# State outputs of a Mamba block issued as pairs of an even and an odd head

### What is the reference?

```python
def step(h, inp):
    dt_t, x_t, B_t, C_t = inp
    dA = jnp.exp(dt_t * A)
    h = h * dA[:, :, None, None] + dt_t[:, :, None, None] * x_t[..., None] * B_t[:, None, None, :]
    y = jnp.einsum('bhpn,bn->bhp', h, C_t)
    return (h, y)
...
h = jnp.einsum('bsh,hi->bsi', residuals, up_w)
h = jnp.square(jax.nn.relu(h))
shared_out = jnp.einsum('bsi,ih->bsh', h, down_w)
```

### What does the change do?

The loop over heads goes in steps of two. TensorE waits for both M of a pair, issues the first product of both heads, then the second product of both, and then the downward products that stood behind either head. The projection of dt comes behind the first pair.

```diff
-                for hd in range(NH):
-                    pe.wait_ge(s["M_ready"], NH * b + hd + 1)
-                    m = L[:, hd % RING, :]
-                    cols = slice(hd * HD, (hd + 1) * HD)
-                    lo, at = (hd % 2) * HD, (hd // 2 % 2) * SEQ
-                    yb = pY[hd // 4]
-                    pe.matmul(yb[lo:lo + HD, at:at + SEQ], xdt[:, 0, cols], m[:, 0:SEQ], start=True, stop=False)
-                    pe.matmul(yb[lo:lo + HD, at + P:at + SEQ], xdt[:, 1, cols], m[:, SEQ:SB], start=False, stop=True)\
-                        .then_inc(s["y_ps"], 1)
-                    more = 1 if last else BETWEEN[hd]
+                for hd in range(0, NH, 2):
+                    pe.wait_ge(s["M_ready"], NH * b + hd + 2)
+                    heads = []
+                    for e in (hd, hd + 1):
+                        lo, at = (e % 2) * HD, (e // 2 % 2) * SEQ
+                        heads.append((pY[e // 4][lo:lo + HD, at:at + SEQ], L[:, e % RING, :],
+                                      slice(e * HD, (e + 1) * HD)))
+                    for yb, m, cols in heads:
+                        pe.matmul(yb, xdt[:, 0, cols], m[:, 0:SEQ], start=True, stop=False)
+                    for yb, m, cols in heads:
+                        pe.matmul(yb[:, P:], xdt[:, 1, cols], m[:, SEQ:SB], start=False, stop=True)\
+                            .then_inc(s["y_ps"], 1)
+                    more = 2 if last else BETWEEN[hd] + BETWEEN[hd + 1]
                     for half, f in downs[n:n + more]:
                         ffn_down(half, f)
                     n += more
-                    if hd == 1 and not last:
+                    if hd == 0 and not last:
                         project_dt(i)
```

### What does the profiler show before the change?

One profiled execution on the slowest core, in us unless ns is written; L12 is line 12 of the kernel. 1 busy time (PEld: TensorE's weight loads), 2 busy tenths in 40 slices (PEclk: granted clock), 3 DMA queues, 4 the chain that ended last, 5 costly groups with the idle time before them and its releaser, 6 DMA issues.

```text
span 336.3 us, 5055 instructions
## 1 busy us (share of the span) xinstructions
PE 297.8 (89%) x1758; PEld 253.5 (75%) x1758; DVE 247.1 (73%) x603; ACT 150.4 (45%) x283; POOL 152.7 (45%) x181
## 2 busy tenths in 40 slices
PE   1999999999999999994985639699999999999990
PEld 1887668876788767882554429599999999999990
DVE  3278964878567884769688939959897887979730
ACT  1763527346165443473015513345564665556400
POOL 5435240331464216467003482417883846645252
PEclk9999999999999999998699567879999999999997
DMA  7949503000050000401000020536564767653032
GB/s 254 363 164 392 210 1 129 0 0 0 0 189 0 0 0 25 163 25 38 2 0 13 22 68 1 172 104 174 185 181 146 185 179 227 193 182 37 1 40 34
DMA packets 14039, 34.45 MB, mean 102 GB/s; under 512 B 1665, under 2 KB 9665, under 8 KB 11969
## 3 DMA queue, kind: packets, MB, share of 16 engines
q1 hardware_dynamic: 10176, 29.41, 24.5%
q0 software_dynamic: 3712, 4.72, 8.6%
q10 hardware_dynamic: 128, 0.03, 0.1%
HBM read 28.89 MB, written 5.28 MB: 102 GB/s over the span
## 4 chain that ended last, share of the span: by engine, by line
PE 61%; DVE 17%; ACT 5%; POOL 4%; issue 4%; DMA 4%; SPq 2%; ACTq 1%; POOLq 0%; DVEq 0%
PE bank L825 22%; PE bank L1105 14%; PE bank L927 9%; PE bank L988 6%; DVE dense L1249 5%; DMA x<-in_x 3%; PE bank L1082 2%; PE bank L989 2%; PE bank L1125 2%; ACT dense L667 1%; PE bank L1135 1%; DVE hs_lo_all L1533 1%; SPq L324 1%; POOL out L554 1%; POOL keep L418 1%
## 5 line engine op out<-in xcount | busy, mean ns | idle before, releaser
L554 POOL DMA_INDIRECT out<-eo,slot x24 | 36.7, 1528 | 44.2 <-DVE eo L1537 36.4
L779 ACT ACTIVATE hs_all<-bank 128x288 f32<-128x288 f32 x64 | 26.4, 413 | 32.9 <-PE bank L825 32.9
L825 PE MATMUL bank<-xT_hi,w_hi 128*128 128x288 f32 x128 | 39.7, 310 | 1.0 <-DVE xT_lo L1525 1.0
L927 PE MATMUL bank<-keep 128*128 128x256 f32 x128 | 39.8, 428 | 0.0
L825 PE MATMUL bank<-xT_hi,w_lo 128*128 128x288 f32 x128 | 39.0, 304 | 0.0
L825 PE MATMUL bank<-xT_lo,w_hi 128*128 128x288 f32 x128 | 38.6, 302 | 0.0
L544 POOL DMA_INDIRECT xg<-xf_s,slot x24 | 29.0, 1208 | 15.4 <-issue 6.6
L1105 PE MATMUL bank<-hs_hi_all,w_hi 128*128 128x288 f32 x112 | 35.7, 319 | 0.0
L1105 PE MATMUL bank<-hs_lo_all,w_hi 128*128 128x288 f32 x112 | 33.9, 303 | 0.0
L1105 PE MATMUL bank<-hs_hi_all,w_lo 128*128 128x288 f32 x112 | 33.9, 303 | 0.0
L825 PE MATMUL bank<-xhT,dense 128*128 128x256 f32 x144 | 33.9, 395 | 0.0
(11 more groups left out here) (224 smaller groups left out, 664.3 us busy)
## 6 DMA issues: line engine op xcount, KB each, us to landing
wraw<-in_w SPq DMA_DIRECT2D x16, 1024.0 KB, 5.6
dense<-da_s SPq DMA_DIRECT2D x8, 512.0 KB, 4.5
dense<-in_in_projT SPq DMA_DIRECT2D x1, 1160.0 KB, 6.5
keep<-in_up SPq DMA_DIRECT2D x1, 1024.0 KB, 8.6
keep<-in_down SPq DMA_DIRECT2D x1, 1024.0 KB, 11.5
xf_s<-xf SPq DMA_DIRECT2D x4, 256.0 KB, 2.1
out<-shn SPq DMA_DIRECT2D x4, 256.0 KB, 2.2
x<-in_x SPq DMA_DIRECT2D x2, 256.0 KB, 5.8
```

Of the source, the lines that this page charges most:

```text
L554: gp.indirect_dma_start(out, bass.IndirectOffsetOnAxis(ap=rows_of(t, c), axis=0), eo[0:SUBS[c], t % 2, c, :], None, compute_op=ALU.add)\
L779: act.activation(hs[:, f, 0:n], pH[f % 3][:, 0:n], ACT.Silu).then_inc(s["hs_ready"], 1)
L825: ins = pe.matmul(out_, l, r, start=(n == 0), stop=(n == len(pairs) - 1))
L927: ins = pe.matmul(pW[half][:, 0:D], tok(u, f, half), wdn[:, f, :], start=(f == 0), stop=(f == KU - 1))
```

### How long did it take before?

| | before |
|---|---|
| median of three runs | 335.97 us (335.48 to 337.0) |
| profiled execution | 338.09 us, span 336.3 us |
| PE busy | 297.8 us (89%) |
| DVE busy | 247.1 us (73%) |
| ACT, POOL busy | 150.4 us (45%), 152.7 us (45%) |
| PE's share of the chain that ended last | 61% |
| of it L927, L988, L989 | 9%, 6%, 2% |

### What happened to the run time?

The edit saved 1.3% of the run time.

| | before | with the pairs |
|---|---|---|
| median, measured side by side | 336.64 us | 332.41 us |
| ratio to before, 95% interval | | 0.9869 [0.9841, 0.9897] |
| the same kernel, measured again on another occasion | 336.83 us | 331.13 us, 0.9839 [0.9795, 0.9883] |
| span of the profiled execution | 336.3 us | 329.5 us |

The change makes the kernel faster by 1.3 to 1.6%, 4 to 6 us. First, the page of the kernel after: busy time by engine, and the chain's shares by engine and line.

A forecast was written before the change was run, and what follows sets the result against it. The prediction took TensorE to bound the state stages, with VectorE's M against the gain; 1.1 us in each of three batches plus 2 in the last made 5.3, to 330.7, shaded to 331.2 us, range 327.5 to 335.5.

The forecast's parts named there:

- the 3.3 us forecast: Batches 0 to 2, state stages: a gain of 1.1 us each, 3 x 1.1 in the sum.
- its 2 us: Last batch: pairs bring head 3 forward, for which VectorE stood waiting 2.57 us; gain taken as 2 us.
- the visits at -1.4 us per batch: TensorE's state stage: halving the changes between 64-column and 128-column work saves four times 0.36, 1.4 us per batch.
- the waits at +2.0: TensorE waiting for the second and sixth M: 0.7 us before the first pair, 1.3 us before the third.
- 0.43 us per pair: Products of even and odd heads, in different PSUM halves, partly overlap: 0.43 us saved of up to 0.64, 1.7 per batch.
- the forecast's own sum for batch 1: Batch 1: 1.4 from visits + 1.7 from overlap - 0.7 - 1.3 for waits = 1.1 us gained.
- the 0.80 of the forecast: TensorE's state stage before the change: a head costs 0.58 + 0.22 = 0.80 us of chain.
- The reading behind the second one: Batch 1, third pair: dt_in, add_Dx(0) and two scans between M4 and M6; M6 near 82.7, TensorE free near 81.4.
- all early M ready: Last batch: all early M are ready and head 0 waits for POOL; part of the case for 2 us.
- Passing the gain on whole: After each stage the chain starts from TensorE's next work, so gains pass on whole: 3 x 1.1 + 2 = 5.3 us.
- The strongest way to the other side: No overlap, waits for M2 and M6 cost 2.0 per batch against 1.4 saved, last batch loses: 338 us; slower given 0.07.

### Why was the prediction right, and which of its steps missed?

The forecast was 331.2 us, within 327.5 to 335.5, and faster; the kernel took 332.41 us (0.9869 of before) and, measured again, 331.13 us (0.9839). Time and direction were right, but the terms of the sum were not: the first three batches gained more than the 3.3 us forecast (4.1 to 4.6 in the traces), the last one less than its 2 us, and the two misses offset each other. That the time came so close is in part luck.

**The cause of the gain is the overlap.** The products of an even and an odd head fill different halves of the PSUM partitions. Issued next to each other they run side by side, so two heads take the 0.87 us of TensorE's time that one took (0.65 for the first products, 0.22 for the second ones). With both heads sent to the same half, and all else of a pair kept, a pair took 1.52 us and the kernel 337.59 us, 1.0018 [0.9988, 1.0048] of before. With the halves put back and the products in the same head-by-head order it took 330.31 us, 0.9826 [0.9797, 0.9854]. The half alone is worth 1.9%. The Trainium skill, "TensorEngine Tiling (Array Packing)", section Key Properties, states that different tiles can load weights and multiply in parallel. The trace agrees, with four 128x256 records in 0.65 us where two took 0.65.

**Fewer visits pay for coarser waits, no more.** A visit is TensorE's change from the 128-column downward products to a head's 64-column products and back; pairs halve the visits, from eight to four per batch. A coarser wait is TensorE waiting for both M of a pair (M is the matrix that VectorE makes for each head) where it waited for one. The forecast priced the visits at -1.4 us per batch and the waits at +2.0. Batch 1, from its first scan to that of batch 2, adds up in steps, each a kernel of its own: 40.29 us before; 42.40 with only the waits of pairs (+2.11); 40.17 with pairs in one half (-2.23); 38.60 with pairs in two halves (-1.57). Grouping brought 2.23 because it also shortened a wait: head 3's output no longer stands behind the downward products of head 2, so VectorE waits 0.19 us for it instead of 1.74, its `add_Dx` and the sixth M come earlier, and TensorE's wait for that M shrinks from 1.27 to 0.40 us. Without these 0.87 the visits brought 1.36, close to the forecast 1.4. The overlap gives that wait back: pairs in two halves arrive earlier and wait 1.34 us again. A price read from the chain for one term holds only beside the other terms. The Trainium skill, "TensorEngine Tiling (Array Packing)", section Key Properties, states that a change of tiling mode drains TensorE. The trace fits it: two downward products cost 1.06 us behind a head, and four cost 1.92 behind a pair, so a further two cost 0.86, which leaves 0.20 per visit ahead of them.

**The overlap was sized too small.** The forecast took 0.43 us per pair, supposing that instructions issued in order would leave only part of the streams together. Measured: 0.65 us per pair (1.52 against 0.87), in either order of the four products, which is the whole of one head's streams. With 0.65 the forecast's own sum for batch 1 gives 2.0 us instead of 1.1; measured were 1.7 (40.29 to 38.60), and the 0.3 between them isn't traced in full. A pair behind a wait costs 0.87 us and not the 0.80 of the forecast, which is 0.14 of it.

**The waits were sized right in batch 1 and carried over wrongly to batch 0.** Forecast: 0.7 us ahead of the first pair and 1.3 us ahead of the third. Trace of batch 1: 0.70 and 1.34. The reading behind the second one left out the fifth M and its two scans, which also stand between the fourth and the sixth M; the time that it gave for the sixth, 82.7 us, was right all the same (82.58). In batch 0, which was forecast to be the same, TensorE waited 1.27 us for the second M.

**The last batch missed most.** The forecast took 2 us, since VectorE stood 2.57 us waiting for head 3 there. With the pairs in the last batch alone the kernel took 336.29 us, 0.9991 [0.996, 1.0022]; with the pairs in the other three alone 330.56 us, 0.9813 [0.9794, 0.9832]. So over all executions that batch is worth at most 1.3 us and perhaps nothing. Two things were left out. First, the forecast had all early M ready there; but TensorE's first product came 5.46 us behind the first scan before (152.74 to 158.20) and 6.82 with the pairs (149.28 to 156.10), released by the second M after 6.09 us of idle time. The timeline of the last batch, first before, then the first and third pair:

```profile
158.20 1.09 PE L988 MATMUL bank<-dense 128*64 128x256 f32 x2 [4.74 <-POOL keep L418]
```

```profile
156.10 1.12 PE L990 MATMUL bank<-dense 128*64 128x256 f32 x4 [6.09 <-DVE dense L1392]
...
164.52 1.00 PE L990 MATMUL bank<-dense 128*64 128x256 f32 x4 [2.24 <-DVE dense L1392]
```

Second, TensorE restarts there at the lower of its two levels (1.2 GHz: granted 0.50 from 156 to 160 us), where a pair's first products take 1.12 us instead of 0.65, and the clock can fall again in this stage: the third pair took 1.00 us behind its 2.24 us of wait. Where the clock came back by 160 us and stayed, the forecast 2 us are there: from the first scan to the last `add_Dx`, two such executions with pairs in the last batch took 17.53 and 17.87 us, and one with single heads there 19.69. In the execution of the change whose clock fell again the same stretch took 19.64. The step that failed is thus the term of 2 us as a sure gain: the pairs bring it when the clock stays up, and the time of the whole kernel doesn't show it. How many executions lose it to the clock, and whether the pairs make that more frequent, stays open; these are four traces.

**Passing the gain on whole.** The forecast passed each batch's gain on to the end of the kernel. That held for batches 1 and 2 (38.60 and 38.67 us against 40.29 and 40.37) and partly for batch 0, which kept 0.75 to 1.19 us. In that batch, with its longer wait for the second M, TensorE reached its next stage only 1.12 us sooner, 15.60 us behind the first scan instead of 16.72 (batch 1: 1.70 sooner, 15.55 instead of 17.25), and in the first profiled execution ScalarE's issue of two DMAs behind it took 1.70 us instead of 1.33.

**The strongest way to the other side did not come.** It supposed no overlap, and 338 us. The kernel with both heads in one half is that case: 337.59 us. The total is near, its terms less so: batches 1 and 2 lost nothing there (40.17 and 40.26 us against 40.29 and 40.37), since the shorter wait for the sixth M made up for what the visits didn't; the loss was in batch 0 and the last batch, 0.58 and 0.47 us.

### What carries over to other kernels?

Two products that fill only 64 output columns should stand next to each other in TensorE's order and fill different halves of the PSUM partitions; here that made two heads cost the time of one, and without the different halves grouping them brought nothing. A group waits for its last input, so price those waits by walking the producing engine's order, batch by batch: here they cost 3.2% when single heads were given the waits of pairs and nothing else. And where TensorE stands idle for microseconds ahead of a stage, grouping its work further may bring nothing in the kernel's time: try the change there by itself, and compare executions at the same granted clock.

### What did the runs show of the hardware?

- The overlap is complete for fp32, where each product is two records: a pair takes 0.87 us of chain in two halves and 1.52 in one. I had expected about two thirds of it.
- It doesn't matter whether the two halves alternate by product or by head: the first products of a pair took 0.65 and 0.66 us, the batches 38.60 us both ways.
- VectorE's scan of 128 columns, 0.40 us alone, took 1.42 us in the last batch of all eight profiles, beside GpSimd's multiplication of the gate. In the profile of the change:

```profile
162.16 1.58 POOL L508 TENSOR_TENSOR dense<-dense 128x512 f32<-128x512 f32 x1 [7.51 <-DVE dense L1398]
162.60 1.42 DVE L1386 TENSOR_TENSOR_SCAN dense<-dense,eye 128x128 f32<-128x128 f32 x1
```

Both read SBUF; that they held each other up is my reading and wasn't tried.
